# A decoder layer's setup rewritten: row-half features, queries by Wq then Wk per head, residual summed in PSUM, eight banks, a new order

### What is the reference?

```python
def favorplus_features(x, proj, eps=EPS):
    xw = jnp.einsum('bhtd,hmd->bhtm', x, proj)
    xw = xw - jnp.max(xw, axis=-1, keepdims=True)
    return jnp.exp(xw) * jnp.exp(-0.5 * jnp.sum(x * x, axis=-1, keepdims=True)) + eps
# self-attention: 16 heads of 8, 32 features
phiQ, phiK = [favorplus_features(T * scale, proj) / math.sqrt(m) for T in (Q, K)]
num = jnp.einsum('bhtm,bhmd->bhtd', phiQ, jnp.einsum('bhtm,bhtd->bhmd', phiK, V))
den = jnp.einsum('bhtm,bhm->bht', phiQ, jnp.sum(phiK, axis=2))[..., None] + EPS
# cross-attention: 16 heads of 64
q, k, v = x @ Wq, context @ Wk, context @ Wv
out = softmax(q @ k.T * SCALE) @ v            # per head, then @ Wo + bo
# the layer
x = layernorm(x + self_attention(x))
x = layernorm(x + cross_attention(x, ctx))
x = layernorm(x + (silu(x @ wg.T) * (x @ wu.T)) @ wd.T)
```

### What does the change do?

Only the setup is rewritten. The feature products, which had all 128 rows against a block-diagonal matrix, become products of 64 rows and 256 columns, issued two at once in different row halves. The combined matrix of Wq and Wk is gone: x1 is multiplied by Wq (8 products for the 16 heads), copied, and multiplied by Wk per head, in plain float32, first for the first pair and later for the other six sequences. The residual is added by a matmul with the identity into the projection's PSUM result. The numerators are computed for each sequence of a pair by itself. All eight PSUM banks are used, each fill named with a bank, and the maxima use them too. Every engine has a new fixed order.

```diff
-                 acc[:, 0, :], acc[:, 1, :]]
+                 acc[:, 0, :], acc[:, 1, :], mx[0][:], mx[1][:]]
...
             split_context(0, 0)
+            keys_eps(0)
+            ffn_values(0)
+            ffn_values(1)
+            keys_eps(1)
+            keys_eps(2)
+            ffn_values(2)
+            keys_eps(3)
+            first_rstd(0)
+            first_rstd(1)
+            first_rstd(2)
+            first_rstd(3)
...
+            def pair_queries_copy(i):
+                src = bank(("qp", i))[:, 0:8 * S].rearrange("p (n q) -> p n q", n=4)
+                evacuate(qp[:, 4 * i:4 * i + 4, 0:2 * S], ("qp", i), src, scale=float(XD) ** -0.5)
+
+            def pair_heads_copy(i, par):
+                after(act, "dve", ("qh", (i, par)))
+                dst = q_all[:, 0:2].rearrange("c b (n two s) -> c two n b s", two=2, s=S)[:, par, 4 * i:4 * i + 4]
+                src = bank(("q0", (i, par)))[0:C, 0:8 * S].rearrange("c (n b s) -> c n b s", n=4, b=2)
+                evacuate(dst, ("q0", (i, par)), src)
+
+            def other_queries_copy(n):
+                evacuate(qp[:, n, 2 * S:], ("qr", n), bank(("qr", n))[:, 0:(B - 2) * S], scale=float(XD) ** -0.5)
+
+            def other_heads_copy(n, par):
+                h = 2 * n + par
+                src = bank(("qs", (n, par)))[0:C, 0:(B - 2) * S].rearrange("c (b s) -> c b s", b=B - 2)
+                evacuate(q_all[:, 2:B, S * h:S * h + S], ("qs", (n, par)), src)
...
-            def residual(j):
...
+            def residual_stats(j):
                 after(dve, "pe", ("self", j))
-                after(dve, "pool", "xbias")
-                done("dve", dve.tensor_tensor(y1[:, j], bank(("self", j))[:, 0:D], x_sb[:, j], ALU.add), ("self", j))
-                after(dve, "dve", ("self", j))
-                done("dve", dve.bn_stats(stats1[:, j], y1[:, j]), ("stats", j))
+                done("dve", dve.bn_stats(stats1[:, j], bank(("self", j))[:, 0:D]), ("stats", j))
...
-            for n, (j, c) in enumerate(MAXES):
-                chunk_max(TU + n, TU + n, j, c)
-                if n == 0:
-                    self_attention(3)
...
+            first_queries_hi(0, 0)
+            first_queries_hi(0, 1)
+            variance(3)
+            first_queries_hi(1, 0)
+            first_queries_hi(1, 1)
+            first_queries_done()
+            layer_norm(3)
+            first_chunk_max(0)
+            first_chunk_max(2)
+            first_chunk_max(4)
+            first_chunk_max(1)
+            first_chunk_max(7)
+            first_chunk_max(5)
+            first_chunk_max(8)
+            first_chunk_max(6)
+            first_chunk_max(10)
+            first_chunk_max(11)
+            first_chunk_max(14)
+            first_chunk_max(15)
+            first_chunk_max(12)
+            first_chunk_max(16)
+            first_chunk_max(9)
+            first_chunk_max(17)
+            first_chunk_max(13)
+            first_chunk_max(3)
+            first_chunk_max(19)
+            first_chunk_max(18)
+            first_chunk_max(20)
+            join_first_maxima()
+            copy_first_maxima()
+            biased()
...
             def fill(name):
-
-                n = FILL_AT[name]
-                if n >= len(banks):
-                    before, engine = FILLS[n - len(banks)]
-                    after(pe, engine, before)
-                return banks[n % len(banks)]
+                if FREED_BY[name]:
+                    after(pe, *FREED_BY[name])
+                return banks[BANK_OF[name]]
...
+            def features_of(n, j, half):
+                rows = slice(64 * half, 64 * half + 64)
+                cols = slice(256 * half, 256 * half + 256)
+                return mm(banks[BANK_OF[("xw", (n, j))]][:, cols], kq_scaled[rows, n, 128 * j:128 * j + 128], projT[rows, cols])
+
+            def features_begin(j):
                 after(pe, "act", "projT")
-                after(pe, "dve", "qT" if n else "kT")
-                done("pe", mm(fill(("xw", (n, j))), kq_scaled[:, n, 128 * j:128 * j + 128], projT[:]), ("xw", (n, j)))
+                after(pe, "dve", "kT")
+                after(pe, "dve", "qT")
+                fill(("xw", (0, j)))
+                fill(("xw", (1, j)))
+                done("pe", features_of(0, j, 0), ("half", (0, j)))
+                done("pe", features_of(1, j, 1), ("half", (1, j)))
+
+            def features_end(j):
+                after(pe, "pe", ("half", (1, j)))
+                done("pe", features_of(0, j, 1), ("xw", (0, j)))
+                done("pe", features_of(1, j, 0), ("xw", (1, j)))
...
             def numerators(j):
-
                 after(pe, "act", ("phiqT", j))
                 after(pe, "dve", ("kv", j))
                 dst = fill(("num", j))
                 for g in range(G):
-                    last = mm(dst[:, 2 * KVW * g:2 * KVW * (g + 1)], phiqT[:, j, g, :],
-                              kv[:, j, g].rearrange("p s c -> p (s c)"))
+                    for par in range(2):
+                        rows = slice(SLOT * par, SLOT * par + SLOT)
+                        last = mm(dst[rows, KVW * g:KVW * (g + 1)], phiqT[:, j, g, rows], kv[:, j, g, par])
                 done("pe", last, ("num", j))
...
+            def project(j):
+                after(pe, "act", ("mergedT", j))
+                after(pe, "pool", "xbias")
+                dst = fill(("self", j))[:, 0:D]
+                mm(dst, mergedT[:, j], wT_self[:, 3], True, False)
+                done("pe", mm(dst, ident[:], x_sb[:, j], False, True), ("self", j))
...
-            def first_queries():
-
-                after(pe, "dve", "x1T_first")
-                after(pe, "act", ("wqk", HEADS4[-1]))
-                for i in range(2):
-                    dst = fill(("q0", i))
-                    for h in range(8):
-                        last = mm(dst[0:C, SLOT * h:SLOT * h + SLOT], wqk[:, 8 * i + h], x1T[:])
-                    done("pe", last, ("q0", i))
+            def pair_queries(i):
+                after(pe, "act", ("x1T", 0))
+                pe.wait_ge(xqk_landed, 32)
+                dst = fill(("qp", i))
+                for n in range(4):
+                    last = mm(dst[:, 2 * S * n:2 * S * (n + 1)], wq_nat[:, 128 * (4 * i + n):128 * (4 * i + n + 1)], x1T[:, 0:2 * S])
+                done("pe", last, ("qp", i))
+
+            def pair_heads(i):
+                after(pe, "act", ("qp", i))
+                after(pe, "act", ("wT", ("k", i)))
+                dst = [fill(("q0", (i, par))) for par in range(2)]
+                for n in range(4):
+                    last = [mm(dst[par][0:C, 2 * S * n:2 * S * (n + 1)], wkT[XD * par:XD * par + XD, 4 * i + n, :],
+                               qp[XD * par:XD * par + XD, 4 * i + n, 0:2 * S]) for par in range(2)]
+                for par in range(2):
+                    done("pe", last[par], ("q0", (i, par)))
+
+            def other_queries(n):
+                for j in PR[1:]:
+                    after(pe, "act", ("x1T", j))
+                dst = fill(("qr", n))[:, 0:(B - 2) * S]
+                done("pe", mm(dst, wq_nat[:, 128 * n:128 * n + 128], x1T[:, 2 * S:]), ("qr", n))
+
+            def other_heads(n):
+                after(pe, "act", ("qr", n))
+                after(pe, "act", ("wT", ("k", n // 4)))
+                for par in range(2):
+                    dst = fill(("qs", (n, par)))[0:C, 0:(B - 2) * S]
+                    last = mm(dst, wkT[XD * par:XD * par + XD, n, :], qp[XD * par:XD * par + XD, n, 2 * S:])
+                    done("pe", last, ("qs", (n, par)))
 
             def first_maxima(n):
-                max_scores(0, 0, TU + n, TU + n, *MAXES[n])
+                j, c = MAXES[n]
+                pe.wait_ge(qhi_ready, 1)
+                for unit in range(TU):
+                    after(pe, "act", ("cthi", unit))
+                dst = fill(("max", n))[:, 0:KC]
+                done("pe", mm(dst, q_hi[0][0:C, 128 * j:128 * j + 128], ct_hi[0][0:C, KC * c:KC * c + KC]), ("max", n))
...
+            numerators(2)
+            numerators(3)
             x1_transpose(0)
-            key_values(2)
-            transposed_context(0)
-            transposed_context(1)
-            turn_merged(1)
             project(1)
-            turn_phiq(2)
-            first_queries()
-            transposed_context(2)
-            numerators(2)
-            transposed_context(3)
-            key_values(3)
-            turn_phiq(3)
-            pe.wait_ge(xvo_landed, 32)
-            weight_transposes("v", 0)
             turn_merged(2)
+            pair_queries(0)
+            project(2)
+            turn_merged(3)
+            pair_queries(1)
+            project(3)
+            pair_heads(0)
+            pair_heads(1)
+            x1_transpose(1)
+            x1_transpose(2)
+            ffn_transpose(2)
+            first_maxima(0)
+            first_maxima(1)
+            first_maxima(2)
+            first_maxima(3)
+            first_maxima(4)
```

(215 more changed lines are left out.)

688 lines of the change are left out of this document (390 added, 298 removed), and 18 rows, old and new, of tables (ACT_SETUP, FILLS, PE_SETUP).

### What does the profiler show before the change?

How to read it: one execution, slowest core, us unless ns; L and a number is a source line. 1 busy time by engine, 2 the same in 40 slices (tenths; PEclk the granted TensorE clock), 3 DMA queues, 4 the chain that set the end, 5 groups by cost and what they waited for, 6 DMA issues and landing times.

```text
span 393.2 us, 6396 instructions
## 1 busy us (share of the span) xinstructions
PE 369.8 (94%) x1981; PEld 309.5 (79%) x1981; DVE 283.2 (72%) x462; ACT 226.6 (58%) x315; POOL 110.7 (28%) x164
## 2 busy tenths in 40 slices
PE   2998989799999999999999999999999999999964
PEld 1677868588888888788887888888878888888863
DVE  1688768599679868966898689668986896654422
ACT  1455546665676667635765676357656763577600
POOL 7347270203122430600432306004323060003000
PEclk9999979999999999999999999999999999999997
DMA  7710000100002000200020002000200010001000
GB/s 192 188 51 1 3 0 2 59 2 0 0 3 72 23 1 3 94 2 0 0 83 11 0 1 94 0 0 0 86 8 0 1 35 0 0 2 53 1 2 6
DMA packets 8469, 10.61 MB, mean 27 GB/s; under 512 B 2820, under 2 KB 6460, under 8 KB 8452
## 3 DMA queue, kind: packets, MB, share of 16 engines
q1 hardware_dynamic: 7310, 9.30, 7.8%
q10 hardware_dynamic: 1142, 1.09, 1.0%
HBM read 10.08 MB, written 0.25 MB: 26 GB/s over the span
## 4 chain that ended last, share of the span: by engine, by line
PE 84%; DVE 6%; issue 5%; ACT 2%; DMA 1%; POOL 0%; ACTq 0%; DVEq 0%; POOLq 0%
PE sc L1021 33%; PE acc L1021 31%; PE mx L1021 15%; PE mx L1099 2%; DVE max_part L870 1%; DMA proj_sb<-in_L_attn_proj_dram 1%; DVE x L818 1%; ACT ct_hi L619 1%; DVE phi L768 1%; DVE feat_max L758 1%; DMA q_hi<-max_row 0%; ACT p_full L651 0%; DVE merged L802 0%; DVE p_lo L887 0%; PE acc L1275 0%
## 5 line engine op out<-in xcount | busy, mean ns | idle before, releaser
L651 ACT ACTIVATE p_full<-sc 125x896 f32<-125x896 f32 x96 | 88.3, 920 | 105.4 <-PE sc L1021 105.2
L870 DVE TENSOR_REDUCE max_part<-mx 128x1 f32<-128x500 f32 x168 | 110.3, 674 | 22.5 <-PE mx L1021 19.8
L887 DVE TENSOR_TENSOR p_lo<-p_full,p_hi 125x896 fp32r<-125x896 f32 x96 | 110.6, 1152 | 19.0 <-ACT p_hi L656 17.7
L656 ACT ACTIVATE p_hi<-sc 125x896 fp32r<-125x896 f32 x96 | 87.6, 913 | 0.0
L1021 PE MATMUL acc<-p_hi,cn_hi 125*97 125x448 f32 x192 | 72.7, 379 | 0.0
L1021 PE MATMUL sc<-q_hi,ct_hi 97*125 97x448 f32 x192 | 72.3, 376 | 0.3 <-DMA q_hi<-max_row 0.3
L1021 PE MATMUL sc<-q_hi,ct_lo 96*125 96x448 f32 x192 | 70.6, 368 | 0.0
L1021 PE MATMUL mx<-ct_hi,q_hi 96*128 96x500 f32 x168 | 67.9, 404 | 2.5 <-DVE max_part L870 1.9
L1021 PE MATMUL sc<-q_lo,ct_hi 96*125 96x448 f32 x192 | 70.2, 365 | 0.0
L1021 PE MATMUL acc<-p_hi,cn_lo 125*97 125x448 f32 x192 | 70.1, 365 | 0.0
L1021 PE MATMUL acc<-p_lo,cn_hi 125*97 125x448 f32 x192 | 69.9, 365 | 0.0
(11 more groups left out here) (197 smaller groups left out, 358.7 us busy)
## 6 DMA issues: line engine op xcount, KB each, us to landing
ctx_nat<-in_ctx_dram SPq DMA_DIRECT2D x8, 562.5 KB
rsum_all<-rsum_dram SPq DMA_DIRECT2D x7, 336.0 KB, 3.0
wq_nat<-in_L_xattn_Wq_dram ACTq DMA_DIRECT2D x1, 512.0 KB, 5.8
wo_nat<-in_L_xattn_Wo_dram SPq DMA_DIRECT2D x1, 512.0 KB, 10.2
wk_nat<-in_L_xattn_Wk_dram ACTq DMA_DIRECT2D x1, 384.0 KB, 7.4
wv_nat<-in_L_xattn_Wv_dram SPq DMA_DIRECT2D x1, 384.0 KB, 8.6
x_sb<-in_x_dram SPq DMA_DIRECT2D x2, 112.0 KB
ffn_int<-in_L_ffn_w_gate_dram SPq DMA_DIRECT2D x1, 192.0 KB, 6.7
```

The lines of the kernel that those rows point to most:

```text
L651: act.activation(p_full[t % 2][:].rearrange("k (s q) -> k s q", s=2), sc[t % 2][0:KP, :, 0:QH], ACT.Exp)
L656: act.activation(p_hi[t % 3][:].rearrange("k (s q) -> k s q", s=2), sc[t % 2][0:KP, :, 0:QH], ACT.Exp).then_inc(phi_ready, 1)
L870: dve.tensor_reduce(max_part[:, j, c:c + 1], mx[at % 2][:, 0:KC], AX.X, ALU.max).then_inc(mx_freed, 1)
L887: dve.tensor_tensor(p_lo[t % 3][:], p_full[t % 2][:], p_hi[t % 3][:].bitcast(F32), ALU.subtract).then_inc(plo_ready, 1)
```

### What were the times without the change?

| | |
|---|---|
| time, three runs | 398.67, 398.33, 393.62 us; median 398.33 us |
| the profiled execution | 395.0 us, span 393.2 us |
| busy over the span | TensorE 369.8 us (94%), VectorE 283.2 us (72%), ScalarE 226.6 us (58%), GpSimd 110.7 us (28%) |
| VectorE busy, 20 to 30, 30 to 40, 40 to 50 us | 8.25, 8.15, 7.71 us |
| TensorE busy, 50 to 60, 60 to 70 us | 8.99, 9.46 us at a granted clock of 0.66 and 1.00 |
| VectorE's first feature maximum | starts at 13.60 us |
| cast of the combined matrix on VectorE | 1.25 us |
| first scores | start at 72.72 us |
| TensorE from 120 to 360 us | busy 238.15 of 240 us |

### What did the forecast say?

VectorE was taken to bound the setup: features from near 14 us, maxima from 42.5 us, 14.2 us of reductions and 3 us more, first scores about 60 us, 13 us sooner. With the loop unchanged, 398.3 - 13 = 385 us, range 376 to 391.

### Did it help?

The kernel now needs 2.7% less time.

The kernel after takes 385.46 us (median of four runs, 385.19 to 386.01) against 397.99 us (393.62 to 398.67); the ratio on record, an estimate over the single executions and not the quotient of the medians, is 0.9728, with a 95% interval of 0.9687 to 0.9768. The profiled execution took 386.01 us with a span of 384.3 us. The first scores start at 63.55 us, 9.2 us earlier than before; the loop behind them takes 320.75 us in this trace and 320.5 us in that of before.

A forecast was written before the change was run, and what follows sets the result against it.

The forecast's parts named there:

- Nothing is won between the maxima by itself; what is won is the start.: Setup, TensorE after the first queries: 14 to 19 us, before not less; the gain is maxima beginning earlier, at 42.5 us.
- VectorE should set the pace.: Setup after the change: VectorE's features from near 14 us, maxima from 42.5 us with 14.2 us of reductions, scores about 60 us.
- The loop is the same work: Loop behind the first scores: same work on a busy TensorE, so the setup's 13 us gain reaches the end.
- The rival, a clock at half speed: Setup: TensorE waits, its clock falls, 19 us of products run at half speed to 81 us; end near 407 us; slower 0.02.
- The time, 385 us: Whole kernel: 398.3 - 13 = 385 us, range 376 to 391, with 0.88 for faster by over 2%.

### Why was the prediction right in its time and wrong in its path?

The main cause of the measured 12.5 us is TensorE's work and clock between the first maximum and the first scores, a stretch that shrank from 29.4 to 19.2 us. Three things shortened it. The V times O products, their transposes and two feed-forward transposes left it: put back, they lengthen it by 4.6 us and cost 5.2 us of time. The products of 64 rows run two at once: issued one at a time they lengthen it by 4.8 us, and the time, with the features whole as well, is 7.6 us longer, of which 4.0 us show in the first scores. And the clock no longer drops: the kernel before, with spare transposes in TensorE's waits and no other edit, ran at a granted clock of 1.00 there, its stretch was 27.0 us, and it took 392.70 instead of 396.68 us. With the first two undone together the stretch is 29.3 us and the time 394.77 us, the same as before within the noise (ratio 0.9966 to 1.0046); so the rest of the change makes the stretch 2.3 us longer than the 27.0 us at a full clock.

- **"Nothing is won between the maxima by itself; what is won is the start."** This step failed. The forecast had the maxima begin at 42.5 us; on VectorE they began at 44.88 us, 1.0 us later than the 43.86 us of before. The way from the features' first reduction to the first maxima matmul did get shorter, from 29.7 to 26.9 us, but the features began at 17.43 us and not near 14 us (before 13.60 us), which used it up. Between the maxima the forecast counted queries and maxima alone, 14 to 19 us (16.5 us measured until the row's transpose), and said that this was no less before. By its own rows that count is 13.5 us before (16 groups of 0.54 and 21 maxima of 0.23 us). What it left out is that the old stretch also held about 4.5 us of V times O work (four groups of 1.04 us and one group of transposes of 0.34 us) and 6.8 us of a clock at half speed.
- **"VectorE should set the pace."** It did not. Its 21 reductions took 0.67 to 0.68 us each, as before, but from 44.35 to 60.91 us the chain of waits is TensorE's, busy 10.00 of the 10 us from 50 us on. With TensorE's pairs issued one at a time and VectorE's reductions left as they were, the first scores came 4.0 us later. Ahead of the maxima, where the forecast summed 28.5 us of VectorE's features, normalizations and waits, the chain is TensorE's as well from 21.97 us on, but for 0.9 us at the first queries' copies; VectorE was busy 17.8 of the 22 us from 22 to 44 us, TensorE 21.9.
- **The loop is the same work.** Right: 320.5 and 320.75 us after the first scores.
- **The rival, a clock at half speed, put on the wrong kernel.** The forecast named the 0.66 of the kernel before and feared it after the change. It was a cost of the kernel before that the change removed, and the sum did not count it.
- **The time, 385 us for 385.46 us measured.** That it came so close is luck: two errors met. The first scores came at 63.55, not 60 us: the features began 3.4 us late, the way to the maxima was 1.0 us shorter than the sum had it, and from the maxima to the scores it was 18.7 us instead of 17.2 us. So the profiled executions differ by 9.0 us, not 13. The rest of the 12.5 us is that the median execution of the kernel before takes 3.0 us more than the profiled one (397.99 and 395.0 us), and that of the kernel after 0.55 us less (385.46 and 386.01 us). Keeping the clock up removes most of this spread: with the spare transposes ten executions of the kernel before lay between 392.02 and 394.02 us, without them sixteen between 393.35 and 398.89 us.

The two steps for the queries win nothing in this stretch. With pairs and placement undone, the queries still by Wq then Wk, the residual in PSUM and the eight banks in use, the kernel took 394.77 us, over the 392.70 us of the kernel before with its clock kept up. One product at a time, the late queries are 16 of 0.64 to 0.73 us plus eight with Wq, where the combined matrix needed 16 groups of 0.54 us. Ahead of the maxima that kernel was quicker: 26.2 us from the features' first reduction to the first maxima matmul, against 29.9 us, of which a later start of the features took back 2.2 us. Which share the queries, the residual in PSUM, the eight banks and the new order have in that was not tried. Nor did placement alone win where it was tried: with V times O moved among the features of the kernel before, whole, and the spare transposes kept, the maxima began 3.4 us later, the stretch stayed at 26.9 us and the time rose from 392.70 to 395.50 us, in part by a new drop of the clock. Why the features begin later after the change was not tried either. The first of them now waits for keys and queries both; and in the profiled execution a weight load of TensorE waited 2.3 us for its matrix to land and the product behind it took 1.92 us, where the kernel after with nothing two at once had 0.5 and 1.13 us and began its features at 14.99 us.

### What carries over to other kernels?

Before asking which engine is slower in a stretch, list all that the stretch holds on each engine, the work that merely happens to stand there included; that list, not the new work alone, says what a reordering is worth. A product of 64 rows should have a partner for the other half: here it took as long alone as two together. Where TensorE waits in small pieces ahead of a busy stretch, look at the granted clock behind it, and try spare work in those waits, which shows the price of the clock in one run. The spare work must stay inside the waits: once other work had moved, ten of the twenty spare transposes stood in the chain and took 2.1 us of it.

### What did the runs show of the hardware?

One float32 product of 64 rows, 96 weight columns and 336 moving columns took 0.73 us alone, standing between others, and two in different row halves 0.74 us together, so the pair is 1.97 times as fast (2 x 0.73 / 0.74); against two neighbours in the same row half, 1.30 us for both, it is 1.76 times. The Trainium skill, "TensorEngine Tiling (Array Packing)", section "Theoretical Speedup", gives up to 2 times for a dimension of at most 64; the trace agrees, with that 1.97. Three float32 products of 128 rows and 336 columns in a row took 1.52 us in the kernel after (47.21 to 48.73 us), 0.51 us each, and one standing between two products of 64 rows 0.76 us (53.22 to 53.98 us with nothing two at once); they have 128 weight columns, so the comparison is rough, but halving the rows without a partner saved nothing that these rows show.

The granted clock fell to its lower level (1.2 of 2.4 GHz) without any long wait: in the kernel before TensorE's single waits from 44 us on were at most 0.6 us, 0.8 us in all between 52 and 54 us, and it came back at 59.9 us, TensorE working without a wait from 54.4 us on. With the waits filled by 20 spare transposes it did not fall. Not every such gap does it: with pairs and placement both undone TensorE was busy 0.94 of 2 us from 22 to 24 us and 1.41 of 2 us from 26 to 28 us, and the clock stayed at 1.00. The Trainium skill, "TensorE: Matmul & The Clock Gate", section "Part 1: The HAM clock gate (the "warmup" mystery)", says that the default is the throttled clock and that activity releases it. On activity the traces agree, with 0.50 from 54 to 58 us in the kernel before and 1.00 there with the waits filled; that the throttled clock is the default none of these rows shows.
